# A two-layer field interaction kernel: another layout of layer 0, chunk 1's layer 0 around the first selections, sums shared by two engines, one small transfer, and two deferred low passes

## The chip, the cores and the metric

The kernel runs on all 8 cores of one Trainium2 chip, each on its own eighth of the batch, with no exchange between them. The metric is device time in microseconds of the slowest core; the profile shows one execution on the slowest core.

## What is computed

```python
# inputs (1024, 32, 64): batch b, field m, dim d.   W0 (128, 32*32), W1 (128, 64*32)
h = x0 = inputs
for i in range(2):
    z = einsum('bhd,bmd->bhmd', h, x0).reshape(batch, H * M, dim)
    out = relu(einsum('bcd,oc->bod', z, W[i]) + b[i][None, :, None])
    if i == 0: h = out[:, :64]; finals.append(out[:, 64:])
    else:      finals.append(out)
return sum(concatenate(finals, axis=1), axis=-1)      # (1024, 192)
```

All in float32. Layer 0 is symmetric: the product of fields a and q needs to be made once, with the sum of its two weights.

## The kernel before

**Chunks and tiles.** A core has 128 batch rows times 64 dims = 8192 columns, in 16 chunks of N = 512. A contraction is a sum over tiles of 128 partitions (products of two fields) by 512 columns, accumulated in one PSUM bank. Layer 1 of a chunk has 16 tiles in 4 groups (1, c, i); layer 0 has one group (0, c, 0) of 4 tiles and a remainder of pairs. Products are made on VectorE: one operand is broadcast over the tiles (the a rows for layer 0, `p_ps[:, i]`, the spread rows of h, for layer 1), the other is `qv`, the four q rows and a v row of each partition. They go to `z`, a ring of RING = 4 groups.

**Three passes or one.** A tile is multiplied either in float32 (`float_tiles`, L626 to L632; each such matmul leaves two records in the trace) or split: ScalarE rounds z to float32r (`zh`, L301), GpSimd takes the difference (`zl`, L456), and TensorE runs three float32r matmuls, high by high, high by low weights (`high_tiles`), low by high (`low_tiles`). `L0_POOL_LOWS` and `L1_POOL_LOWS` (L55, L56) say for each group how many tiles are split in this way; `L1_PLACE_LOWS` (L57) says where the fourth tile is also split, with its product made in place in `p_ps` (L503), rounded by ScalarE (L304) and differenced by VectorE (L508). The weights are split alike into w0h, w0l, w1h, w1l (L376, L444, L368, L449).

**Layer 0.** Outside the head (`contract0`) three tiles come from z; the fourth, and a remainder of 40 field pairs (a field with itself or with others of its block of four, `PAIRS`), are made in place in `au_ps`, which ScalarE filled from `au` (`fetch`, L294), rounded together into `pair_h` (L311) and differenced by `low_pair` (L512, L513). The remainder's three passes lie side by side in one tile, so that one matmul with `wuv` does them. In the head (chunks 0 to 2, HEAD = 3, `head_contract`) everything is float32, with the pairs as a fifth matmul.

**The start.** Chunk 0's rows come from 32 fields by selections: seven float32r matmuls (`pick_head_fields`) with 0/1 matrices `picks`. h of chunks 0 and 1 is spread by selections too (`pick_p`: four matmuls with the rounded h, four with its rest, `low_h`); from chunk 2 on by transfers (`spread_h`). The layer 0 weights arrive in three pieces, two copies each, which GpSimd adds (L442). Three matmuls of 512 zero columns run ahead (WARM_UP).

**Order.** Every engine's queue is written out by hand and runs in order; waits are semaphores. `order()` puts group (0, 1, 0) before (1, 0, 2), (0, 2, 0) before (1, 1, 0), (0, 3, 0) before (1, 1, 2), and (0, c + 3, 0) after (1, c, 3). A product waits for `group_done` of the group four before it. SP issues the loads: x0, weights, w1 in four pieces, then for each chunk `au` (a and u rows), the q rows straight from `fields`, the v rows, and the spread of h. GpSimd's queue issues b0, b1, takes and hpicks. ScalarE makes `relu_h` (h from out0), `sums0` (eight activations with an accumulated sum of 64 columns each, L321) for the other half of layer 0's outputs, and `relu1`, whose result VectorE reduces (`sums1`, L538). TensorE may overwrite out0 only after both `h_ready` and `sum0_ready`.

Of the kernel before, what the change touches and what calls it, by code (L numbers as in the profile page):

```python
# [5 lines left out]
F32 = mybir.dt.float32  # L6
F32R = mybir.dt.float32r
# [11 lines left out]
FIELD_SLOTS = 4  # L19
RING = 4  # L20
HEAD = 3
WARM_UP = 3
W0_PIECES = [slice(0, 1), slice(1, 3), slice(3, 5)]
# [3 lines left out]
HEAD_PLACES = [(0, 2), (1, 0), (1, 2)]  # L27
# [4 lines left out]
PAIRS = 40  # L32
COPY1, COPY2, COPY3 = [(0, 0, 40)], [(40, 0, 24), (104, 24, 16)], [(64, 0, 40)]
# [21 lines left out]
L0_POOL_LOWS = [0] * 4 + [1, 0] * 5 + [1, 3]  # L55
L1_POOL_LOWS = [[0, 0, 3, 3], [3, 1, 3, 3]] + [[3, 3, 3, 3]] * 10 + [[3, 3, 3, 1], [3, 2, 3, 3], [2, 2, 2, 3], [3, 1, 3, 3]]  # L56
L1_PLACE_LOWS = [[0, 0, 0, 0]] * 2 + [[1, 1, 0, 0]] + [[1, 0, 0, 1], [0, 0, 0, 0]] * 4 + [[1, 0, 0, 1], [0, 0, 0, 1], [1, 0, 1, 1], [1, 0, 1, 0], [0, 1, 1, 1]]  # L57


def build(nc, fields, spread, spread_v, picks, hpicks, w0, w1, takes, b0, b1, outT):  # L60
# [21 lines left out]
    with ExitStack() as ctx:  # L82
# [9 lines left out]

        qv = sb("qv", [P, FIELD_SLOTS, 5, N])
        au = sb("au", [P, 2, 2, N])
# [4 lines left out]
        pair_h = sb("pair_h", [P, 2, N], F32R)  # L99
        pair_l = sb("pair_l", [P, N], F32R)  # L100
        h_high, h_low = pair_h[0:H, 0], pair_h[0:H, 1]
        hpicks_r = pair_l[0:H].rearrange("p (t o) -> p t o", o=P)

        h = sb("h", [H, 2, N])
        p_sb = sb("p_sb", [P, 2, 4, N])
        r1 = sb("r1", [P, N])

        head_pairs = [h[0:PAIRS, c % 2] for c in range(HEAD)]

        staged = [p_sb[:, s].rearrange("p i n -> p (i n)") for s in range(2)]  # L110
        staged_w0 = staged[0][:, 0:10 * P].rearrange("p (t s o) -> p t s o", s=2, o=P)
        x0 = staged[0][0:H, 10 * P:14 * P]
        picks_sb = staged[1][0:H, 0:7 * P].rearrange("p (t o) -> p t o", o=P)
        x0_r = zl[0:H, 3, 2]
        picks_r = zl[0:H, 3, 0:2].rearrange("p t n -> p (t n)")[:, 0:7 * P].rearrange("p (t o) -> p t o", o=P)
        w0f = sb("w0f", [P, 5, P])
        w0h = sb("w0h", [P, 5, P], F32R)
        w0l = sb("w0l", [P, 5, P], F32R)
        wuv_low = sb("wuv_low", [P, P])
        wuv = sb("wuv", [P, P], F32R)  # L120
# [3 lines left out]
        takes_sb = sb("takes_sb", [P, 2])  # L124
        b0_sb = sb("b0_sb", [P, 1])
        b1_sb = sb("b1_sb", [P, 1])
# [4 lines left out]
        au_ps = ps("au_ps", [P, 2, N])  # L131
# [9 lines left out]
        hpicks_loaded = sem("hpicks_loaded")  # L141
# [3 lines left out]
        u0_picked = sem("u0_picked")  # L145
        v0_picked = sem("v0_picked")
        a0_copied = sem("a0_copied")
        u0_copied = sem("u0_copied")
# [7 lines left out]
        qv_loaded = [sem(f"qv_loaded{s}") for s in range(FIELD_SLOTS)]  # L156
        au_loaded = [sem(f"au_loaded{s}") for s in range(FIELD_SLOTS)]
# [5 lines left out]
        head_pairs_ready = sem("head_pairs_ready")  # L163
        au_ready = sem("au_ready")
# [6 lines left out]
        pair_ready = sem("pair_ready")  # L171
        pair_h_ready = sem("pair_h_ready")
        pair_l_ready = sem("pair_l_ready")
# [4 lines left out]
        first_group_half_ready = sem("first_group_half_ready")  # L178
        p_ready = sem("p_ready")
        r1_ready = sem("r1_ready")  # L180
        sum0_ready = sem("sum0_ready")
# [11 lines left out]
        def qv_count(c):  # L193

            return 16 * 2 * (c // FIELD_SLOTS + (fields_of(c) > 0))

        def au_count(c):

            return 16 * (c // FIELD_SLOTS + (0, 2, 2, 1)[fields_of(c)])

        def p_spread_count(c):

            return 16 * (c // 2)

# [5 lines left out]
        def _(sp):  # L210
            def load_q(c):
                rows = bass.AP(fields.tensor, c * 32 * N, [[0, 16], [4 * N, 8], [1, 4 * N]])
                sp.dma_start(qv[:, fields_of(c), 0:4].rearrange("p j n -> p (j n)"), rows).then_inc(qv_loaded[fields_of(c)], 16)

            def load_head(c):
                if c == 2:

# [560 lines left out]
```

## Time and profile before

| | us |
|---|---|
| median of 2 timed runs | 272.64 (272.51 to 272.76) |
| profiled execution | 275.13 |
| its span, first to last instruction, slowest core | 273.3 |
| spans of the eight cores | 269.1 to 273.3 |
| TensorE, VectorE, ScalarE, GpSimd busy | 263.1, 237.7, 223.8, 230.4 |
| moved by DMA | 43.97 MB |

Busy time is that of an engine's instructions; TensorE's is pipelined, so that a busy TensorE is not one at its peak, and the spacing of the starts tells what a matmul costs.

### The profile page before, as it was taken

What the parts mean: (1) busy time and instruction counts of PE and PEld (TensorE: products, weight loads), DVE (VectorE), ACT (ScalarE), POOL (GpSimd) and SP (SyncE); (2) the same over time, 40 slices, a digit from 0 to 9 for tenths busy, and PEclk for the clock granted to TensorE, in tenths of its full rate; (3) what the DMA queues carried; (4) which work ended last, traced back from release to release, by engine and by line L of the source; (5) the groups of instructions that cost most, each with busy time, mean ns of one, the idle gap of its engine ahead of it and who ended that gap; (6) DMA issues with size and microseconds to landing.
All of it is one profiled execution on the core that took longest, in us unless ns stands there. A gap on an engine that the chain in (4) does not pass through costs nothing.

```text
span 273.3 us, 2888 instructions; the slowest of 8 cores (269.1 to 273.3 us)
## 1 busy us (share of the span) xinstructions
PE 263.1 (96%) x907; PEld 171.3 (63%) x907; DVE 237.7 (87%) x191; ACT 223.8 (82%) x445; POOL 230.4 (84%) x85
## 2 busy tenths in 40 slices
PE   7689999999899999999999999999999999999994
PEld 3233464566657667677767766677667766876763
DVE  2419869996999999999999999999999999999771
ACT  2444283889999999999999999999999999989461
POOL 3217672694989999999999999999999999998992
PEclk9876999999999999999999999999999999999999
DMA  4897596668988977979797877899786853240000
GB/s 115 206 272 160 145 230 163 138 184 170 271 203 223 184 209 161 243 174 190 198 185 207 191 191 173 213 174 244 154 180 142 189 117 67 62 96 2 0 0 10
DMA packets 16055, 43.97 MB, mean 161 GB/s; under 512 B 1928, under 2 KB 2248, under 8 KB 14120
## 3 DMA queue, kind: packets, MB, share of 16 engines
q1 hardware_dynamic: 15784, 43.42, 68.1%
q10 hardware_dynamic: 80, 0.23, 0.3%
q0 software_dynamic: 176, 0.13, 0.2%
q8 instruction: 7, 0.11, 0.2%
q14 instruction: 8, 0.07, 0.1%
HBM read 29.00 MB, written 0.10 MB: 106 GB/s over the span
## 4 chain that ended last, share of the span: by engine, by line
PE 75%; DVE 7%; POOL 5%; ACT 5%; DMA 3%; issue 3%; SPq 0%; ACTq 0%
PE out L631 23%; PE out L643 15%; PE out L637 14%; PE out L638 14%; POOL zl L456 5%; DVE z L497 5%; DMA p_sb<-w 3%; PE out L621 3%; ACT out L321 2%; ACT zh L301 1%; PE p_ps L604 1%; PE p_ps L601 1%; PE out L699 1%; PE out L693 1%; PE out L692 1%
## 5 line engine op out<-in xcount | busy, mean ns | idle before, releaser
L456 POOL TENSOR_TENSOR zl<-z,zh 128x1536 fp32r<-128x1536 f32 (+2 forms) x69 | 217.0, 3176 | 21.6 <-ACT zh L301 20.8
L497 DVE TENSOR_TENSOR z<-p_ps,qv 128x2048 f32<-128x2048 f32 (+1 forms) x63 | 130.9, 2102 | 0.0
L301 ACT ACTIVATE zh<-z 128x1536 fp32r<-128x1536 f32 (+2 forms) x69 | 92.3, 1345 | 16.2 <-DVE z L497 15.9
L637 PE MATMUL out<-zh,w1h 128*128 128x512 f32 x197 | 79.2, 402 | 0.0
L638 PE MATMUL out<-zh,w1l 128*128 128x512 f32 x197 | 77.1, 391 | 0.0
L643 PE MATMUL out<-zl,w1h 128*128 128x512 f32 x197 | 71.3, 473 | 1.8 <-POOL zl L456 1.8
L631 PE MATMUL out<-z,w1f 128*128 128x512 f32 x118 | 60.2, 610 | 0.1
L643 PEld LDWEIGHTS out<-zl,w1h 128*128 128x128 f32 x197 | 36.5, 188 | 28.7 <-issue 16.8
L637 PEld LDWEIGHTS out<-zh,w1h 128*128 128x128 f32 x197 | 37.0, 188 | 11.2 <-issue 2.8
L638 PEld LDWEIGHTS out<-zh,w1l 128*128 128x128 f32 x197 | 37.0, 188 | 9.0 <-issue 1.0
L321 ACT ACTIVATE out<-out,b_sb 64x64 f32<-64x64 f32 x128 | 35.3, 276 | 0.4
L631 PEld LDWEIGHTS out<-z,w1f 128*128 128x128 f32 x118 | 22.9, 195 | 12.1 <-issue 8.3
L333 ACT ACTIVATE p_ps<-p_sb 128x1024 f32<-128x1024 f32 x28 | 28.6, 1020 | 0.3
L631 PE MATMUL out<-z,w0f 128*128 128x512 f32 x60 | 27.7, 592 | 0.0
L474 DVE TENSOR_TENSOR z<-au_ps,qv 128x1536 f32<-128x1536 f32 x13 | 22.8, 1754 | 4.6 <-PE out L643 4.6
L321 ACT ACTIVATION_READ_ACCUMULATOR out<-out,b_sb 64x1 f32 x128 | 25.4, 198 | 0.2
L363 ACT ACTIVATE r<-out,b_sb 128x512 f32<-128x512 f32 x16 | 10.9, 681 | 11.5 <-PE out L643 11.5
L631 PEld LDWEIGHTS out<-z,w0f 128*128 128x128 f32 x60 | 11.3, 189 | 9.8 <-issue 8.9
L508 DVE TENSOR_TENSOR zl<-p_ps,zh 128x512 fp32r<-128x512 f32 x21 | 14.3, 681 | 2.8 <-ACT zh L304 2.8
L479 DVE TENSOR_TENSOR au_ps<-au_ps,qv 128x1024 f32<-128x1024 f32 x13 | 15.9, 1223 | 0.0
L621 PE MATMUL out<-z,w0f 128*128 128x512 f32 x24 | 12.8, 678 | 2.4 <-POOL w0f L442 2.2
L538 DVE TENSOR_REDUCE sum<-r 128x8 f32<-128x512 f32 x16 | 10.8, 676 | 4.8 <-ACT r L363 4.8
(70 smaller groups left out, 204.0 us busy)
## 6 DMA issues: line engine op xcount, KB each, us to landing
qv<-fields SPq DMA_DIRECT2D x15, 1024.0 KB, 10.0
p_sb<-h SPq DMA_DIRECT2D x56, 256.0 KB, 4.4
au<-spread SPq DMA_DIRECT2D x13, 512.0 KB, 4.8
qv<-spread_v SPq DMA_DIRECT2D x13, 256.0 KB, 9.8
w1f<-w SPq DMA_DIRECT2D x4, 256.0 KB, 9.5
p_sb<-w SPq DMA_DIRECT2D x2, 256.0 KB, 8.7
au<-spread SPq DMA_DIRECT2D x2, 256.0 KB
p_sb<-picks ACTq DMA_DIRECT2D x1, 224.0 KB, 3.7
```

Source lines behind the costliest of these rows:

```text
L301: nc.scalar.activation(zh[:, slot(item), some], z[:, slot(item), some], ACT.Copy).then_inc(zh_ready, 1)
L321: last = nc.scalar.activation(row, row, ACT.Relu, bias=b0_sb[H:P], accum_out=sum0[H:P, c * BPC + b:c * BPC + b + 1])
L333: nc.scalar.activation(p_ps[:, some], p_sb[:, c % 2, some], ACT.Copy).then_inc(p_ready, 1)
L456: nc.gpsimd.tensor_tensor(zl[:, slot(item), some], z[:, slot(item), some], zh[:, slot(item), some].bitcast(F32), ALU.subtract).then_inc(zl ...
L474: nc.vector.tensor_tensor(z[:, slot(item), 0:3], au_ps[:, 0].unsqueeze(1).to_broadcast([P, 3, N]), qv[:, fields_of(c), 0:3], ALU.mult).the ...
L479: nc.vector.tensor_tensor(au_ps[:], au_ps[:], qv[:, fields_of(c), 3:5], ALU.mult).then_inc(pair_ready, 1)
L497: nc.vector.tensor_tensor(z[:, slot(item), 0:n], p.unsqueeze(1).to_broadcast([P, n, N]), q[:, 0:n], ALU.mult).then_inc(z_ready, 1)
L621: last = nc.tensor.matmul(out0[:], w0f[:, j], z[:, slot(item), j], start=j == 0, stop=False)
L631: last = nc.tensor.matmul(out, w[j], z[:, slot(item), j], start=opens and j == 0, stop=closes and j == tiles[-1])
L637: nc.tensor.matmul(out, wh[j], zh[:, slot(item), j], start=opens and j == 0, stop=False)
L638: nc.tensor.matmul(out, wl[j], zh[:, slot(item), j], start=False, stop=False)
L643: last = nc.tensor.matmul(out, wh[j], zl[:, slot(item), j], start=False, stop=closes and j == tiles[-1])
```

## The change

**Layout of layer 0.** A partition now has a field `center` and four `leaves`, the fields at cyclic distance 1 to 16 from it, so that all pairs of different fields are in four tiles (the distance of 16 once), and the remainder is the 32 squares. Rows are stored as center and four leaves side by side, 5 x 512 values a partition, in one buffer `qa` with FIELD_SLOTS = 5, loaded by one transfer a chunk. Layer 1 uses the same leaves, with W1 reordered. The squares are made by ScalarE's Square: `fetch` is now a Copy of 512 columns into `a_sq_ps[:, 0]` and a Square of 512 columns into `a_sq_ps[:, 1]`; the in-place product on VectorE is of 512 columns instead of 1024. Their weights are a tile of their own, `w0_squares`.

**The head.** HEAD = 2. Squares of chunks 0 and 1 are split too (Square, rounding, difference of 32 rows) and take one float32r matmul. Chunk 0 has five selections. `picks` and `hpicks` are one transfer of 8-bit values, widened in the kernel. Chunk 1's rows come in three pieces; its layer 0 goes to a PSUM bank of its own, two tiles ahead of the selections of h of chunk 0 and two behind. Chunk 2 goes the way of all later chunks. The first group of layer 1 is made by one product instruction instead of two.

**Sums.** In chunks 0, 5, 8, 9, 10, 11 and 13 (`ACT_SUMS0`) ScalarE sums as before; in the other nine `relu_h` covers all 128 rows and VectorE reduces the upper 64 of them.

**Small transfer, order.** b0, b1 and takes are one transfer on SP; GpSimd's queue issues none. WARM_UP is 512, 512 and 256 columns. Layer 1 splits 207 tiles instead of 197, layer 0 outside the head 14 of 42 instead of 9 of 39. `L1_LATE` defers the low passes of (1, 0, 2) and (1, 3, 2) into the next group. The last group's three differences are made by VectorE instead of GpSimd.

```diff
-FIELD_SLOTS = 4
+FIELD_SLOTS = 5
-HEAD = 3
-WARM_UP = 3
-W0_PIECES = [slice(0, 1), slice(1, 3), slice(3, 5)]
+HEAD = 2
+WARM_UP = [512, 512, 256]
+W0_PIECES = [slice(0, 1), slice(1, 3), slice(3, 4)]
-HEAD_PLACES = [(0, 2), (1, 0), (1, 2)]
+HEAD_PLACES = [(0, 0), (1, 0), (1, 2)]
-L0_POOL_LOWS = [0] * 4 + [1, 0] * 5 + [1, 3]
-L1_POOL_LOWS = [[0, 0, 3, 3], [3, 1, 3, 3]] + [[3, 3, 3, 3]] * 10 + [[3, 3, 3, 1], [3, 2, 3, 3], [2, 2, 2, 3], [3, 1, 3, 3]]
-L1_PLACE_LOWS = [[0, 0, 0, 0]] * 2 + [[1, 1, 0, 0]] + [[1, 0, 0, 1], [0, 0, 0, 0]] * 4 + [[1, 0, 0, 1], [0, 0, 0, 1], [1, 0, 1, 1], [1, 0, 1, 0], [0, 1, 1, 1]]
+L0_POOL_LOWS = [0, 0, 1, 0, 3, 0, 2, 0, 1, 0, 1, 0, 1, 1, 1, 3]
+L1_POOL_LOWS = [[0, 1, 3, 3], [2, 2, 3, 3], [3, 3, 2, 3], [3, 4, 2, 3], [2, 3, 3, 3], [3, 3, 3, 3], [3, 3, 3, 3], [3, 3, 3, 3], [3, 3, 3, 3], [3, 3, 3, 3], [3, 3, 3, 3], [3, 3, 3, 3], [3, 3, 3, 1], [3, 2, 3, 3], [2, 2, 2, 3], [3, 1, 3, 3]]
+L1_PLACE_LOWS = [[0, 0, 0, 0], [0, 0, 1, 1], [0, 0, 0, 1], [1, 0, 0, 1], [1, 0, 1, 0], [1, 0, 1, 0], [1, 0, 0, 1], [1, 0, 0, 1], [1, 0, 1, 0], [1, 0, 0, 1], [1, 0, 1, 1], [1, 0, 0, 1], [0, 1, 0, 1], [1, 0, 1, 1], [1, 0, 0, 1], [0, 1, 1, 1]]
+ACT_SUMS0 = [0, 5, 8, 9, 10, 11, 13]
...
+            sp.dma_start(small_sb[:], small).then_inc(small_loaded, 16)
+            sp.dma_start(w0f[:, 4], w0_squares).then_inc(w0_squares_loaded, 16)
+            sp.dma_start(qa[:, 1, 0:2], rows[1, :, 0:2]).then_inc(rows1_piece_loaded[0], 16)
+            sp.dma_start(qa[:, 1, 2:3], rows[1, :, 2:3]).then_inc(rows1_piece_loaded[1], 16)
+            sp.dma_start(qa[:, 1, 3:5], rows[1, :, 3:5]).then_inc(fields_loaded[1], 16)
             load_w1(0)
...
             load_w1(3)
+            load_fields(2)
...
+            load_fields(5)
+            for c in range(CHUNKS - 2):
                 spread_h(c + 2)
+                if c > 0 and c + FIELD_SLOTS < CHUNKS:
+                    load_fields(c + FIELD_SLOTS)
...
-                nc.scalar.activation(au_ps[:], au[:, c % 2], ACT.Copy).then_inc(au_ready, 1)
+                nc.scalar.activation(a_sq_ps[:, 0], qa[:, fields_of(c), 0], ACT.Copy).then_inc(a_ready, 1)
+                nc.scalar.activation(a_sq_ps[:, 1], qa[:, fields_of(c), 1], ACT.Square).then_inc(squares_ready, 1)
...
+                act.wait_ge(q0_used, 1)
+                head_square(0, p_ps[:, 0])
+                act.wait_ge(w0_squares_loaded, 16)
+                nc.scalar.activation(w0h[:, 4], w0f[:, 4], ACT.Copy).then_inc(wsq_high_ready, 1)
...
-                nc.vector.tensor_tensor(au_ps[:], au_ps[:], qv[:, fields_of(c), 3:5], ALU.mult).then_inc(pair_ready, 1)
+                nc.vector.tensor_tensor(a_sq_ps[:, 0], a_sq_ps[:, 0], qa[:, fields_of(c), 4], ALU.mult).then_inc(last_ready, 1)
+                nc.vector.tensor_reduce(sum0[H:P, c * BPC:(c + 1) * BPC], h[H:P, c % 2].rearrange("p (b d) -> p b d", d=DIM), AX_X, ALU.add).then_inc(sum0_dve_ready, 1)
...
+            low_square(0)
+            square_weights()
+            for k in range(2):
+                dve.wait_ge(rows1_piece_loaded[k], 16)
+                head_products(1, slice(k, k + 1)).then_inc(z01_piece_ready, 1)
             low_h(0)
+            dve.wait_ge(fields_loaded[1], fields_count(1))
+            head_products(1, slice(2, 4)).then_inc(z_ready, 1)
...
             pick_head_fields()
+            first_contract()
+            head_contract(1, range(2))
+            pick_p(0)
+            head_contract(1, range(2, 4))
```

## Rows read from the trace of the kernel before

**Rows 1.** Spans and granted clocks of two of the cores.

```profile
core 3: 270.4 us, clock 0.994
core 7: 273.3 us, clock 0.981
```

**Rows 2.** Stretches of core 7: length, busy PE, PEld, DVE, ACT, POOL, clock, DMA share, GB/s.

```profile
6.24:21.46 15.22, 11.81 (x25) 5.27 (x26) 5.13 (x8) 7.43 (x22) 3.40 (x4) 0.80 0.94 237
21.46:35.02 13.56, 13.56 (x26) 5.54 (x26) 11.69 (x6) 3.90 (x7) 9.94 (x5) 0.85 0.63 149
35.02:48.08 13.06, 13.06 (x41) 7.11 (x40) 11.62 (x7) 8.37 (x22) 6.28 (x3) 1.00 0.79 194
48.08:67.90 19.82, 19.31 (x65) 11.76 (x64) 17.39 (x15) 17.98 (x46) 13.60 (x6) 1.00 0.75 167
67.90:96.87 28.97, 27.70 (x104) 18.82 (x103) 28.71 (x26) 28.26 (x56) 27.83 (x9) 1.00 0.92 220
...
142.12:172.09 29.97, 29.97 (x112) 20.86 (x112) 28.73 (x23) 28.63 (x56) 29.16 (x10) 1.00 0.80 193
```

**Rows 3.** The same view of core 3, first selection to first layer 1 matmul.

```profile
6.36:18.83 12.47, 9.20 (x25) 4.18 (x26) 5.13 (x8) 7.14 (x20) 3.16 (x4) 0.99 0.98 233
```

**Rows 4.** Chain that ended last: start us, length us, what.

```profile
101.75 0.86 PE out L631 x2
102.61 0.70 PE out L643 x3
...
268.97 0.92 PE out L643 x4
```

**Rows 5.** The page's groups of instructions: TensorE, records and mean ns.

```profile
L637 PE MATMUL out<-zh,w1h 128*128 128x512 f32 x197 | 79.2, 402 | 0.0
...
L631 PE MATMUL out<-z,w1f 128*128 128x512 f32 x118 | 60.2, 610 | 0.1
...
L631 PE MATMUL out<-z,w0f 128*128 128x512 f32 x60 | 27.7, 592 | 0.0
```

**Rows 6.** Timeline of core 7, TensorE, the second weight piece.

```profile
11.54 4.54 PE L621 MATMUL out<-z,w0f 128*128 128x512 f32 x6 [2.23 <-POOL w0f L442]
```

**Rows 7.** Timeline of core 0, GpSimd, differences of w1.

```profile
19.68 2.50 POOL L449 TENSOR_TENSOR w1l<-w1f,w1h 128x512 fp32r<-128x512 f32 x2 [1.66 <-ACT w1h L368]
```

**Rows 8.** Timeline of core 7, VectorE and GpSimd.

```profile
39.23 3.97 DVE L467 TENSOR_TENSOR h<-au,qv 40x512 f32<-40x512 f32 x1
...
22.42 7.47 POOL L449 TENSOR_TENSOR w1l<-w1f,w1h 128x512 fp32r<-128x512 f32 x4 [1.68 <-ACT w1h L368]
...
37.84 4.81 POOL L456 TENSOR_TENSOR zl<-z,zh 128x1536 fp32r<-128x1536 f32 x1 [1.85 <-ACT zh L301]
...
261.55 6.94 POOL L456 TENSOR_TENSOR zl<-z,zh 128x1536 fp32r<-128x1536 f32 x2 [0.42 <-ACT zh L301]
```

**Rows 9.** Groups by shape on core 7: busy us, mean ns, idle before.

```profile
L456 POOL TENSOR_TENSOR zl<-z,zh 128x1536 fp32r<-128x1536 f32 x56 | 196.4, 3532 | 19.0 <-ACT zh L301 18.2
L497 DVE TENSOR_TENSOR z<-p_ps,qv 128x2048 f32<-128x2048 f32 x42 | 94.8, 2279 | 0.0
L301 ACT ACTIVATE zh<-z 128x1536 fp32r<-128x1536 f32 x56 | 82.5, 1481 | 15.6 <-DVE z L497 15.5
...
L497 DVE TENSOR_TENSOR z<-p_ps,qv 128x1536 f32<-128x1536 f32 x21 | 36.7, 1747 | 0.0
...
L321 ACT ACTIVATE out<-out,b_sb 64x64 f32<-64x64 f32 x128 | 35.3, 276 | 0.4
...
L321 ACT ACTIVATION_READ_ACCUMULATOR out<-out,b_sb 64x1 f32 x128 | 25.4, 198 | 0.2
...
L479 DVE TENSOR_TENSOR au_ps<-au_ps,qv 128x1024 f32<-128x1024 f32 x13 | 15.9, 1223 | 0.0
...
L503 DVE TENSOR_TENSOR p_ps<-p_ps,qv 128x512 f32<-128x512 f32 x21 | 14.6, 693 | 0.3
...
L338 ACT ACT_TABLE_LOAD x1 | 1.3, 1283 | 1.3 <-PEq L772 1.3
```

## Prediction: what binds, what each part is worth, and what else could happen

> **What bounds the kernel now.** I read the spans of the cores first, then stretches of the slowest core, then the chain that ended last, then durations by form. The profiled execution is 275.1 us: a span of 273.3 us on core 7 and 1.8 us around it. Core 3, like the others, spans about 270 us [rows 1], so the two timed runs (median 272.64 us) are what an ordinary core plus 1.8 gives. Core 7 is 3 us longer before its layer 1 begins: the stretch from the first selection matmul to the first layer 1 matmul is 15.22 us there and 12.47 us on core 3 [rows 2, 3].
>
> In the stretches the reader is to see TensorE: from 96.87 us on it never stops (29.97 of 29.97 us in the one shown), with VectorE at 28.73, ScalarE 28.63 and GpSimd 29.16 [rows 2]. The chain of waits says the same: TensorE pieces, a two-record float32 tile 0.86 us (call it F), three float32r matmuls 0.70 us, so R = 0.231 us each, and the last low pass starts at 268.97 us [rows 4]. Two chunks of steady work hold 89 R and 11 F = 20.6 + 9.5 = 30.0 us, which is the stretch. A tile written as three R costs 0.69 instead of 0.86.
>
> Counting the kernel by its lists: 693 R and 104 F. Layer 1 has 197 split tiles and 59 float ones (118 records), layer 0 outside the head 30 float ones (60 records) [rows 5]. At these prices that is 160.1 + 89.4 = 249.5 us. From the first selection (6.24 us) to the end of TensorE (269.9) there are 263.7 us, so 14.2 us are lost. Where: 6.24 to 21.46 us holds 15 R and 5 F = 7.8 us of work in 15.2, lost 7.4; 21.46 to 35.02 holds 13 F = 11.2 in 13.6, lost 2.4 (granted clock 0.85: part of it ran at the lower of the two levels); 35.02 to 48.08: 26 R + 7 F = 12.0 in 13.1, lost 1.0; 48.08 to 67.90: 41 R + 11 F = 18.9 in 19.8, lost 0.9; 67.90 to 96.87: 88 R + 7 F = 26.3 in 29.0, lost 2.6; nothing after [rows 2]. An ordinary core loses 11 in all.
>
> **TensorE's work.** Selections 7 to 5: -2 R = -0.5. Two head chunks close with one R instead of one F: -1.3. Chunk 2 leaves the head: 5 F become 2 F + 7 R, -1.0. Layer 1 splits 207 tiles instead of 197: -1.7. Layer 0 splits 4 more outside chunk 2: -0.7. New total 742 R + 85 F = 171.4 + 73.1 = 244.5 us, 5.0 us less. This is on the path wherever TensorE is the bound, so I take all of it.
>
> **The head.** Selections still start near 6.2 us: the warm-up is 256 columns shorter, but it had ended just when the operands were ready. Five selections, first tile at 8.2. The next tile waits for the summed weights; on core 7 TensorE stood 2.23 us for that, until 11.54 [rows 6]. Before, what the queues carried until the third piece was 1.1 MB (fields 0.13, picks 0.22, hpicks 0.13, weights 0.64) plus part of the layer 1 weights; now 0.13 + 0.07 + 0.51, then squares' weights 0.06. At the 237 GB/s of that stretch [rows 2] 0.4 MB is 1.7 us; I take 1.2 us earlier, second tile at 9.8 us. Three F to 12.4, one R: layer 0 of chunk 0 is done at 12.8. The squares' weights must be there by then: one copy on ScalarE and two small VectorE operations, about 1 us after landing near 10.2. Then ScalarE: two selections' copies of 1.0, the hpicks copy 0.6, rounding at 13.0 to 13.7, relu to 14.3.
>
> Here the order pays: two F of chunk 1 (rows of 0.51 MB needed by 13 us) run at 13.2 to 15 while the rounding goes on. Their products stand on VectorE ahead of low_h(0), so a late first piece would hold that too. Selections 15.0 to 16.9, two F and the closing R to 19.4, first layer 1 product on VectorE in between (16.1 or behind the chunk 1 products, 17.3 to 19.5). Layer 1 starts at 19.5 with chunk 1's layer 0 behind it; 6.2 to 19.5 holds 1.2 + 7.3 + 1.9 = 10.4 us of work: 2.9 lost instead of 7.4.
>
> Next, tile group (1,0,1) now splits a tile and waits for the second w1l. ScalarE rounds w1 at 18.7 to 21.0 (behind the squares and the 2.4 us of sums0(0)); GpSimd's differences take 1.25 us each when undisturbed, as two did on core 0 [rows 7], instead of the 1.87 (7.47 for four) beside VectorE's two-SBUF products of chunk 1 [rows 8]. They are done at 24.5; the wait is nothing, group ends 26.2. The low pass of (1,0,2) is put into (1,0,3), so its GpSimd pass (25.8 to 29.3) is not awaited. Carrying every queue on in this way (VectorE 2.20 and 1.66 per product, 0.60 per single, ScalarE 1.40 per three, GpSimd 3.51) [rows 9] I find TensorE at the end of (1,1,1) at 43.6, of (1,1,3) at 52.7, of (1,2,3) at 67.5 us, with each GpSimd pass landing 0 to 2 us ahead. What makes this possible is that ScalarE no longer spends 8 x (0.28 + 0.20), 2.4 us with overlap, on sums of chunks 1 to 4 [rows 9]; VectorE takes a reduction of 512 columns instead, priced like a single, 0.6 to 0.69. The fields of chunk 2 are behind 2.1 MB plus 1.0 MB of w1: 4.4 MB at 0.23 per us from 0.6 MB at 6 us is 22.5 us, and ScalarE asks at 26. SP's queue has no more au loads with waits; load c+5 stands behind spread_h(c+2), needed 30 us later.
>
> VectorE's 40-row pair product of chunk 2 took 3.97 us (the 128-row single takes 0.69) while a GpSimd pass ran, and that pass took 4.81 instead of 3.5 [rows 8, 9]; both go with chunk 2's departure from the head. The Trainium skill, SBUF — State Buffer, Who interferes with whom, says that a VectorE instruction with two SBUF inputs contends with a GpSimd one that reads SBUF; by it chunk 1's products and the last low pass, which moves to VectorE, could each wait one pass. The trace agrees on the first kind. By that rule the last pass could cost up to 3.5 us; by the rows, the GpSimd passes that began at 261.55 end the earlier one near 265.1 [rows 8], when that product's rounded copy is just ready, so nothing.
>
> **Lost time after.** Head 2.9; one stretch at the lower clock 1.7 (core 3's mean of 0.994 over 270.4 us is 1.6 us [rows 1]; core 7 had more); middle 0.4 until 67 us. Then balance, below, 2.0. Sum 7.0 against 14.2: -7.2. Four POOL-issued transfers also go; nothing waited on them, nothing is gained. The rest after 269.9 us stays (relu, reduction, store: 3.4 us).
>
> **Steady balance.** For the stretch 142 to 172 us: TensorE 29.97 - 0.3 = 29.7. VectorE: two more places at 2 x 0.60 - 0.54 each, +1.3; pair product 1.23 to 0.69 twice, -1.1; one reduction +0.6: 29.6. GpSimd 29.16 unchanged. ScalarE: one block of sums less (-2.4), two single copies more (+1.0): 27.2. A neighbouring pair (chunks 6, 7) has VectorE at 30.2 against 29.7. Over chunks 4 to 13 the sums are TensorE 148.0 by the lists; VectorE 29.6, 30.2, 29.0, 29.7 and 30.9 by pairs, 149.4; GpSimd's 126 tiles at 29.16/25 each, 147.0: three engines within 2%. Bounds: 0 if the ring of four hides it, 5 if bubbles of 0.4 a chunk remain; I take 2.0, nearer the trace, where GpSimd at 29.16 of 29.97 cost TensorE nothing.
>
> **Sum.** 273.3 - 5.0 - 7.2 = 261.1, plus 1.8 = 262.9 us, say 263.0; against the median 272.64 a ratio of 0.965.
>
> **Rivals.** (A) As above, 0.73; its own range 260 to 266.5. (B) The three engines in balance cannot all run: VectorE's ring waits come on top, 0.5 us in each of 13 chunks = 6.5 instead of 2.0: 267.5. For it: VectorE over TensorE in half of the pairs. Against: nothing lost before at 97%. 0.13. (C) First loads late: squares' weights land with their 128 short rows after 13 us, or the chunk 1 rows after 16. ScalarE and VectorE stand in order behind them; 3 us late is 266, 5 us is 268. SP's issue was blocked before at this depth. 0.09. (D) Other side: ScalarE's Square needs another table than Copy and Relu. The load took 1.28 us [rows 9]; twice per fetch is 2.6 us in chunks 2 to 15. Where ScalarE keeps the sums its 14.3 + 0.3 a chunk becomes 17.2: 2.4 over TensorE's 14.8 in six chunks, 14 us more: 277 us. It decides once loads come in more than one chunk in three. 0.05. The Trainium skill, ScalarE activation tables: per-element evaluation and per-set limits, What a function is on this engine, has functions of different sets one load apart and of one set none; the trace shows one load for Copy and Relu and cannot tell for Square.
>
> A gives faster; of B and C together 0.05 is faster and 0.16 within 2% (about what a measurement of this kernel can tell from no change: below 267.2 or not), 0.01 slower; D is slower. So faster 0.78, same 0.16, slower 0.06. The range 260.0 to 268.0 leaves out D and the ends of B and C.
>
> **What would show it.** TensorE's first layer 1 matmul near 19.5 us on an undisturbed core (before 18.8 to 21.5, but now with chunk 1's layer 0 done); (1,2,0) begun near 57 us instead of 67.9; one ACT_TABLE_LOAD; TensorE idle under 0.5 us per chunk after 70 us; GpSimd's w1l passes at 1.3 us. Wrong if TensorE idles on zl or z from chunk 3 on (B), if the wait before (0,1) or the selections names a DMA (C), or if the clock stays at its lower level for long in the first 30 us.

## The result: every execution at 282 us, and the profile after

The changed kernel takes 282.46 us (median of 11 runs, 282.35 to 282.63). Its ratio to the kernel before is 1.03, with an interval of 1.0227 to 1.0373: slower, where 263.0 us was predicted and the range ended at 268.0. To read the ratio one must know that the kernel before ran at about 290 us in six of the ten runs of this comparison, which puts its median over all ten at 289.87 us, and that the ratio sets the changed kernel beside the other four, at 272.51 to 276.3 us.

The cores and the page of the changed kernel, the first lines of its parts 1 and 2 (engines; slices of the span):

```profile
core 3: 279.8 us, clock 0.891
core 5: 280.7 us, clock 0.891
```

```profile
span 280.7 us, 2813 instructions; the slowest of 8 cores (279.8 to 280.7 us)
...
PE 274.3 (98%) x918; PEld 188.8 (67%) x918; DVE 247.5 (88%) x225; ACT 212.8 (76%) x336; POOL 226.7 (81%) x84
...
PEclk9988888888888888888888888999999999999999
```

Before, the cores stood at 0.981 to 0.994 [rows 1]. Now TensorE is busier and the granted clock is below full in slices 3 to 25 of 40. The stretches of core 5 answer to [rows 2], with the same columns:

```profile
6.02:19.19 13.17, 12.88 (x33) 6.54 (x33) 10.08 (x13) 11.13 (x31) 5.22 (x6) 0.90 0.98 274
19.19:30.00 10.81, 10.81 (x26) 5.30 (x24) 10.81 (x5) 6.75 (x9) 10.81 (x7) 0.81 0.94 323
30.00:61.90 31.90, 31.90 (x102) 21.96 (x102) 28.79 (x26) 20.84 (x25) 22.34 (x9) 0.81 0.40 95
61.90:100.00 38.10, 38.10 (x125) 27.02 (x124) 33.74 (x32) 31.09 (x49) 31.46 (x11) 0.81 0.56 157
100.00:150.00 50.00, 50.00 (x164) 35.64 (x163) 45.09 (x41) 37.38 (x55) 42.08 (x13) 0.81 0.52 137
190.00:240.00 50.00, 48.90 (x189) 34.90 (x188) 48.98 (x46) 44.27 (x64) 47.94 (x18) 1.00 0.45 115
```

The level is 0.81, between the full clock and half of it. It is granted on all eight cores from about 12 us to about 174 us. In it TensorE never stops and the others have room: VectorE 45.09 and GpSimd 42.08 in 50 us, against 48.98 and 47.94 at full clock. TensorE issues 164 matmuls in 50 us, against 189. The start, in TensorE's timeline:

```profile
6.02 0.79 PE L616 MATMUL out<-zl 64*128 64x512 f32 x1
6.61 1.42 PE L618 MATMUL p_ps<-zl 64*128 64x512 f32 x4
8.32 3.67 PE L642 MATMUL out<-z,w0f 128*128 128x512 f32 x8 [0.28 <-DVE z L576]
11.52 0.70 PE L646 MATMUL out<-zh,wsq 128*128 128x512 f32 x1
12.12 2.34 PE L655 MATMUL a_sq_ps<-z,w0f 128*128 128x512 f32 x4
...
19.19 4.37 PE L726 MATMUL out<-z,w1f 128*128 128x512 f32 x8
...
27.85 0.43 PE L673 MATMUL out<-zh,w1h 128*128 128x512 f32 x1
28.11 0.43 PE L674 MATMUL out<-zh,w1l 128*128 128x512 f32 x1
28.38 0.43 PE L673 MATMUL out<-zh,w1h 128*128 128x512 f32 x1
```

All four tiles of chunk 0 run without a pause from 8.32 us, eight records in 3.67. Before, TensorE stood 2.23 us ahead of the second on core 7 [rows 6], 1.48 on core 3, and 0.16 to 0.82 on the other six; core 6 had the shortest pause:

```profile
9.90 2.84 PE L621 MATMUL out<-z,w0f 128*128 128x512 f32 x6 [0.16 <-POOL w0f L442]
```

Now GpSimd adds all three pieces of the weights between 6.10 and 7.93 us. From 12.1 us on, four records of chunk 1 take 2.34 us instead of 1.98, and in layer 1 the float32r matmuls start 0.26 us apart instead of 0.231. Layer 1 itself begins at 19.19 us (predicted 19.5), so the head did what it should, and the time goes after it.

Not every core is caught. In the 12 executions of the changed kernel the cores go by pairs (0 and 1, 2 and 3, and so on): 37 of 48 pairs have a clock of 0.89 and a span near 280.4, the other 11 are at 1.00 and a median of 263.6 us. Each execution has at least one of the former, and the slowest core sets the time.

The start tells the two kinds of pairs apart. Three profiles of this kernel (this one and those of its two further runs below) show 12 pairs. In the nine at 0.89 both cores run the eight records of chunk 0 in 3.67 us; in each of the three at full clock one core takes 4.86 to 4.94, though the view gives its clock as 1.00 there. Core 1, of a pair at full clock, and core 7, of the pair at 0.89, in the last of them:

```profile
8.45 4.89 PE L642 MATMUL out<-z,w0f 128*128 128x512 f32 x8
```

```profile
8.31 3.67 PE L642 MATMUL out<-z,w0f 128*128 128x512 f32 x8 [0.34 <-DVE z L576]
```

The spans fit. The slowly starting cores span 263.6 to 263.7 us and their partners 261.4 to 262.2, and in all 21 pairs at full clock, of 22 executions, one core spans 263.6 us or more.

### The profile page after: what moved, and what is told of

Read it like the earlier page. It is cut to its first block, busy times and chain, and to the rows that moved or that the text cites. A ratio compares the mean times of both kernels' runs of the same rounds, so it can differ in the third digit from the quotient of the medians.

```text
span 280.7 us, 2813 instructions; the slowest of 8 cores (279.8 to 280.7 us)
## 1 busy us (share of the span) xinstructions
PE 274.3 (98%) x918; PEld 188.8 (67%) x918; DVE 247.5 (88%) x225; ACT 212.8 (76%) x336; POOL 226.7 (81%) x84
## 4 chain that ended last, share of the span: by engine, by line
PE 73%; DVE 10%; POOL 7%; ACT 7%; issue 3%; ACTq 0%
PE out L679 14%; PE out L726 14%; PE out L673 13%; PE out L674 13%; PE out L667 8%; POOL zl L477 7%; DVE z L512 4%; ACT zh L302 3%; PE out L763 2%; PE a_sq_ps L655 2%; PE out L642 1%; DVE z L490 1%; PE out L758 1%; PE out L757 1%; PE out L751 1%
## 5 line engine op out<-in xcount | busy, mean ns | idle before, releaser
L477 POOL TENSOR_TENSOR zl<-z,zh 128x1536 fp32r<-128x1536 f32 (+3 forms) x71 | 216.9, 3081 | 32.0 <-ACT zh L302 32.0
L512 DVE TENSOR_TENSOR z<-p_ps,qa 128x1536 f32<-128x1536 f32 (+1 forms) x64 | 128.4, 2018 | 5.4 <-PE out L679 3.1
L302 ACT ACTIVATE zh<-z 128x1536 fp32r<-128x1536 f32 (+3 forms) x72 | 94.5, 1321 | 10.6 <-DVE z L512 5.1
L490 DVE TENSOR_TENSOR z<-a_sq_ps,qa 128x1536 f32<-128x1536 f32 x14 | 24.6, 1754 | 7.4 <-PE out L679 7.4
L667 PE MATMUL out<-z,w0f 128*128 128x512 f32 x56 | 29.7, 664 | 0.0
L378 ACT ACTIVATE r<-out,small_sb 128x512 f32<-128x512 f32 x16 | 11.0, 686 | 18.0 <-PE out L679 18.0
L518 DVE TENSOR_TENSOR p_ps<-p_ps,qa 128x512 f32<-128x512 f32 x32 | 22.2, 694 | 0.5
L305 ACT ACTIVATE zh<-p_ps 128x512 fp32r<-128x512 f32 x32 | 18.8, 588 | 4.8 <-DVE p_ps L518 4.8
L316 ACT ACTIVATE tail_h<-a_sq_ps 128x1024 fp32r<-128x1024 f32 x14 | 14.4, 1025 | 6.8 <-DVE a_sq_ps L495 5.2
L324 ACT ACTIVATE h<-out,small_sb 128x512 f32<-128x512 f32 (+1 forms) x15 | 10.2, 683 | 10.5 <-PE out L758 10.4
L332 ACT ACTIVATE out<-out,small_sb 64x64 f32<-64x64 f32 x56 | 15.4, 275 | 0.2
```

The source lines that it names most:

```text
L302: nc.scalar.activation(zh[:, slot(item), some], z[:, slot(item), some], ACT.Copy).then_inc(zh_ready, 1)
L477: nc.gpsimd.tensor_tensor(zl[:, slot(item), some], z[:, slot(item), some], zh[:, slot(item), some].bitcast(F32), ALU.subtract).then_inc(zl ...
L490: nc.vector.tensor_tensor(z[:, slot(item), 0:3], a_sq_ps[:, 0].unsqueeze(1).to_broadcast([P, 3, N]), qa[:, fields_of(c), 1:4], ALU.mult).t ...
L512: nc.vector.tensor_tensor(z[:, slot(item), 0:n], p.unsqueeze(1).to_broadcast([P, n, N]), q[:, 0:n], ALU.mult).then_inc(z_ready, 1)
L518: nc.vector.tensor_tensor(p_ps[:, i], p_ps[:, i], qa[:, fields_of(c), 4], ALU.mult).then_inc(place_ready, 1)
L667: last = nc.tensor.matmul(out, w[j], z[:, slot(item), j], start=opens and j == 0, stop=closes and j == tiles[-1])
```

## The experiments

Theories. **V**: in the changed kernel real values are multiplied at full clock without a pause from 8 us on, and the 0.81 stretch follows from that. **P**: the dense pace does it, whatever the values. **D**: the denser transfers of the start do it. **L**: it is luck of the chip, unrelated to the kernel. **W**: too short a warm-up. In the expectations from the fifth on, S stands for the pace or the place alone, which is P here. What is counted in each run is the pairs of cores with a mean clock under 0.93 ("low"). The first four kernels ran on one chip, beside the kernel before: 275.41 us once and 289.9 to 291.36 in six executions, 9 of 28 pairs low (mean clock 0.89, span 288.1 us in the median), the other cores spanning 270.3.

**The changed kernel again** (no edit).

> The changed kernel itself, beside the others of this call. Its trace had a mean granted clock of 0.89 on all eight cores (0.81 from 12 to 174 us) and a span of 280.7 us, where the kernel before had 0.98 to 0.99 and 270. Theory P (TensorE's lack of a pause in its first 12 us brings the 0.81 stretch): most cores again at 0.89, spans 280, 282.4 us. Theory D (the denser transfers at 10 to 30 us, up to 323 GB/s, bring it): the same. Theory L (chance of the execution, not the kernel): some executions with every core at 0.99 and 263 to 266 us.

282.43 us (282.28 to 283.57), 13 of 16 pairs low. The other six cores span 262.9 us in the median. It is no accident of one chip, and 17.4 us lie between a low core (280.3) and one at full clock.

**A pause ahead of the second tile**, as long as before.

```diff
+                    if j == 1:
+                        pe.wait_ge(q0_copied, 2)
```

> The changed kernel, but TensorE's second tile of chunk 0 also waits for the two ScalarE copies of chunk 0's rows, so that TensorE pauses some 2.4 us near 9 to 11.5 us as the kernel before did. Nothing else changes. Theory P: most or all cores keep a granted clock near 0.99, spans 264 to 266, about 267 us, in most executions. Theory D: transfers are the same, so 0.89 remains on most cores, spans 282, 284 us. Theory L: as often as in the unchanged one.

269.29 us (269.28 to 269.33), no pair of 16 low. In TensorE's timeline the pause is the bracket:

```profile
8.31 1.10 PE L644 MATMUL out<-z,w0f 128*128 128x512 f32 x2 [0.35 <-DVE z L576]
11.54 5.49 PE L644 MATMUL out<-z,w0f 128*128 128x512 f32 x6 [2.12 <-ACT qa L363]
```

Idling 2.12 us made the kernel 13.1 us faster. The pause has a price of its own: after it the granted clock of this core is 0.50, the lower of the two levels, and the next six records took 5.49 us (2.74 at full clock). In this profile each pair has one core that resumed slowly (4.54 to 5.49 us) and one that did not (2.84), so this run alone does not tell whether the pause or the slow core of each pair kept the clock up.

**No warm-up matmuls** (`WARM_UP = []`).

> The changed kernel without the three zero matmuls ahead, so that TensorE is idle until 6 us and its clock rises later. Theory P: the clock rises some us later, the selections and first tiles run at half speed (2 to 4 us more), and the 0.81 stretch is gone or rarer: 266 to 268 us. Theory D: 0.81 stretch remains, 283 to 286 us.

265.95 us in the median of five (three at 265.67 to 265.95, two at 282.62 and 291.58), 2 of 20 pairs low and a third at 0.946. The first tiles ran slowly:

```profile
7.30 6.48 PE L642 MATMUL out<-z,w0f 128*128 128x512 f32 x8
```

Eight records in 6.48 us instead of 3.67, 4.99 to 6.48 on the eight cores: the same values at the pace of the lower level or partly so, though the view gives the clock as 1.00 here too, and the stretch is rare. So the missing 256 warm-up columns (W) are not the cause; less warm-up helps.

**The kernel before, with its pause filled by zeros**: four float32 matmuls on a zero tile between the first two tiles.

```diff
+                        if j == 1:
+                            pe.wait_ge(a0_copied, 1)
+                            for _ in range(4):
+                                nc.tensor.matmul(out1[:], r1[:, 0:P], r1[:], start=True, stop=True)
```

> The kernel before, with four float32 matmuls on zeros (into a bank that is free then) between the first and second tile of chunk 0, so that TensorE does not pause at 9 to 11.5 us. They add at most 1 us of path. Theory P: the 0.81 stretch comes on more cores and in more executions than in the kernel before: 288 to 292 us. Theory D: transfers are those of before, so it is as the kernel before in the same call.

275.45 us (275.28 to 275.68), no pair of 16 low. All eight cores of the profile run the six records behind the fill in 2.74 us. The pace of the changed kernel's start, in the kernel before, brings nothing of the kind: P fails. The fill runs past the pause and costs 2.6 us of span (272.9 against 270.3).

The next four ran on a chip where all four profiles show short stretches at 0.81 again and again, the first of them beginning between 16 and 48 us; the kernel before took 287.18 us there (283.96 to 290.93, 13 executions) with mean clocks of 0.90 to 0.93. The changed kernel itself was not among them.

**The same fill on real values**: `w0f[:, 0]` and `z[:, 0, 0]` in place of `r1` in the edit above.

> The kernel before with the same four filling matmuls as e4_before_filled, at the same place, but on real weights and products instead of zeros (their result is not used). Theory V (float32 matmuls on real values, at full clock and without pause from 8 us on, bring the 0.81 stretch; zeros at the same pace do not): 0.89 on most cores, spans 290, about 292 us. Theory S (it is the pace or the position in time, values do not matter): as with zeros, all cores at 0.985 to 0.994, 275 us.

288.45 us (286.4 to 290.54), ratio 1.0084 (1.0038 to 1.013). Inconclusive here; repeated below.

**Zeros in chunk 0**: tiles 2 to 4 of chunk 0's layer 0 multiply a zero tile, so that part of chunk 0's result is left out.

```diff
-                    last = nc.tensor.matmul(out0[:], w0f[:, j], z[:, 0, j], start=j == 0, stop=False)
+                    last = nc.tensor.matmul(out0[:], w0f[:, j], (z[:, 0, j] if j == 0 else r1[:]), start=j == 0, stop=False)
```

> The changed kernel, but tiles 1 to 3 of chunk 0's layer 0 multiply zeros instead of the products (that part of the sum is left out, so chunk 0's outputs are not the reference's); every wait and every duration is the same. Theory V: no 0.81 stretch or a rare one, spans 261 to 264, about 265.5 us. Theory S: as the changed kernel, 0.89 on most cores, 282.4 us.

274.92 us, ratio 0.9604 (0.9541 to 0.9668).

**Three zero matmuls between the first and second tile**, nothing left out.

```diff
+                    if j == 1:
+                        pe.wait_ge(a0_copied, 1)
+                        for _ in range(3):
+                            nc.tensor.matmul(out1[:], r1[:, 0:P], r1[:], start=True, stop=True)
```

> The changed kernel with three float32 matmuls on zeros (2.6 us) between the first and second tile of chunk 0, full result. Theory V: real work at full clock starts later, as in e2_pause, but no idle time lets the clock fall to its lower level: all cores near 1.0, spans 264 to 265, about 266.5 us, under e2_pause's 269.3. Theory S, by pace: 0.89 on most cores, 284 us.

276.11 us (274.26 to 285.34, the last with two pairs at 0.88), ratio 0.9631 (0.9565 to 0.9696).

**A long warm-up** (`WARM_UP = [512] * 6`).

> The changed kernel with six zero matmuls of 512 columns ahead instead of 1280 columns in all, which holds the selections back by some 2.5 us; behind them the head is unchanged and as dense. If the limit looks at what happens by about 12 us of the run: no 0.81 stretch or a rare one, 266 to 267 us. If it follows some 3.5 us of dense real work wherever that lies: 0.81 stretch from about 14.5 us, 284 to 285 us.

276.12 us (275.73 to 276.7), ratio 0.9641 (0.9574 to 0.9709). On this chip all three variants of the changed kernel give 275 to 276 us, also the long warm-up, which keeps the real values and has their first tile at 11.80 us instead of 8.32. That says little without the changed kernel beside it, so the decisive ones were repeated on a third chip; the long warm-up was not, and its question stays open. There the kernel before took 275.31 once and 289.78 to 290.87 in six executions, 8 of 28 pairs low.

**The changed kernel, a third time** (no edit).

> The changed kernel, the control for this call: e5 to e8 ran on a chip where the kernel before too has a mean granted clock of 0.91 to 0.93 on every core, in short stretches of 0.81 from about 48 us on, and cannot tell about the stretch from 12 to 174 us. On a chip like that of e1 to e4: 0.89 on most cores, 282.4 us. On one like that of e5 to e8: 0.92 to 0.94 everywhere, 275 to 277 us, against 284 to 291 of the kernel before.

282.42 us (282.22 to 282.5), 17 of 24 pairs low.

**The three zero matmuls again.**

> As e7_zero_fill (three float32 matmuls on zeros between the first and second tile of chunk 0). On a chip like that of e1 to e4, theory V (real values at full clock and without pause from 8 us on bring the long stretch): near 1.0 on all cores, spans 264 to 265, 266.5 us; theory S (pace alone): 0.89, 284 us.

266.68 us (266.63 to 268.11), no pair of 16 low, every core between 263.7 and 266.3 us. This kernel computes everything and is under both, at 275.31 and 282.42 here. Its start keeps TensorE as busy as the changed kernel's:

```profile
9.25 2.74 PE L639 MATMUL out<-r 128*128 128x512 f32 x6
11.83 2.74 PE L646 MATMUL out<-z,w0f 128*128 128x512 f32 x6
```

**Zeros in chunk 0 again** (part of chunk 0 left out).

> As e6_zeros_in_chunk0 (tiles 1 to 3 of chunk 0 multiply zeros, that part of the sum is left out; same pace). On a chip like that of e1 to e4, theory V: near 1.0 on all or nearly all cores, 265.5 us. Theory S: 0.89 on most, 282.4 us.

265.53 us (265.43 to 265.92), no pair of 16 low. Instruction for instruction this is the changed kernel, transfers too, at the same times; only what three tiles multiply differs. Two pairs of its profile have both cores at full pace from 7.4 to 8.0 us on (2.74 us for the six records on zeros), so that slow starts do not explain it. P and D fail, and so does L: 30 of 40 pairs were low in these two further runs of the changed kernel.

**The kernel before, filled with real values, again.**

> As e5_before_filled_data (the kernel before with four float32 matmuls on real values in TensorE's pause at 9 to 11.5 us). On a chip like that of e1 to e4, theory V: the long stretch on most cores in every execution, 290 to 292 us, where zeros in the same place (e4) gave 275.4 in every one. Theory S: 275 us as with zeros.

294.34 us (294.11 to 294.4), all 16 pairs low. Stretches of its slowest core, columns as in [rows 2]:

```profile
core 4 of [0, 1, 2, 3, 4, 5, 6, 7], span 292.6 us
...
100.00:150.00 50.00, 50.00 (x162) 35.20 (x161) 41.22 (x31) 41.18 (x73) 42.20 (x14) 0.81 0.70 165
185.00:235.00 50.00, 50.00 (x187) 34.90 (x187) 48.12 (x40) 47.31 (x92) 47.90 (x16) 1.00 0.78 180
```

Four matmuls in the kernel before, at one place: on zeros 0 of 16 pairs low, on real values 16 of 16, with the same 0.81 to about 175 us. The two ran on two chips, on which the kernel before had 9 and 8 of 28 pairs low. This carries the changed kernel's loss over to a kernel with nothing else of the change, and V holds.

The next four ran on a fourth chip: before at 273.08 to 275.61 in four executions and 290.26 to 291.4 in three, 4 of 28 pairs low. They ask which part of the change removed the pause, and what the other terms are worth once the clock is full.

**The weights later**: the first two w1 pieces are requested behind the first weight piece instead of behind all of them.

```diff
+                if k == 0:
+                    load_w1(0)
+                    load_w1(1)
...
-            load_w1(0)
-            load_w1(1)
```

> The changed kernel with the first two pieces of w1 (0.5 MB each) requested right after the first piece of the layer 0 weights, so that the second and third piece arrive later; nothing is added to TensorE. If the early arrival of these pieces is what let chunk 0's tiles run without a pause, TensorE now stands 2 to 4 us between the first and the second tile, no core shows the long stretch at 0.81, and the time is 265 to 269. If not the missing pause but some other part of the change brings 0.81, it stays: 282 us or more, with the pause in the timeline.

267.31 us (267.07 to 269.06), no pair of 16 low. The pause is back, 0.55 to 1.99 us on seven of the cores (the eighth starts its tiles slowly instead):

```profile
8.32 1.10 PE L643 MATMUL out<-z,w0f 128*128 128x512 f32 x2 [0.46 <-DVE z L577]
10.66 4.36 PE L643 MATMUL out<-z,w0f 128*128 128x512 f32 x6 [1.24 <-POOL w0f L460]
```

So it is the earlier weights (fewer and smaller transfers ahead of them) that closed the pause, and by the order of two transfers it is there again, with a time like that of the kernel with the added pause (269.29). That no pair was low is weaker evidence here than there, as the changed kernel was not run on this chip and low pairs were rarer on it.

**One zero matmul instead of three** (`range(1)`).

> The changed kernel with one float32 matmul of zeros (0.86 us) between the first and the second tile, instead of three. If 0.86 us of zeros, or of delay, ahead of the tiles of real values is enough, no core shows the long stretch at 0.81 and the time is 264.5 to 265.5, 1.7 us under that with three. If it takes the longer fill, some pairs of cores show 0.81 from 12 us to 174 us, and the time is 282.

265.61 us in the median of four: 264.81, 264.97, 266.25 and 298.2. The last has two pairs low, at 0.845 and 0.816 over the whole run, lower than the 0.89 of the stretch. Cores at full clock span 262.8 us in the median, 1.7 less than with three (264.5). The time is what the smaller fill was to give, but one execution of four is lost, and not at the rival's 282 us.

**ScalarE keeps all sums** (three zeros, `ACT_SUMS0 = list(range(16))`).

> The changed kernel with the three zero matmuls between the first and the second tile (266.7 us on another chip, all cores at clock 1.00), and the sums of layer 0's upper half made by ScalarE in all 16 chunks, as before the change. My steps: ScalarE gains 2.4 us less 1.0 us of copies in each of nine chunks, so that a pair of steady chunks has ScalarE at 31 of TensorE's 29.7; from chunk 2 to 12 ScalarE binds by 0.7 us a chunk: 5 to 9 us slower, 272 to 276. Rival (the sharing was only relief for an engine that has room): within 1 us of 266.7, and TensorE's idle time names VectorE or GpSimd and not ScalarE.

269.74 us (268.56 to 289.3, the last with one pair low). Cores at full clock span 266.3 us: 1.8 us more, not 5 to 9. The direction is right and the size is not.

**The split lists of before** (three zeros; `L0_POOL_LOWS`, `L1_POOL_LOWS`, `L1_PLACE_LOWS` as before the change).

> The changed kernel with the zero matmuls, and with the lists of split tiles of the kernel before. By the prices 0.231 and 0.86 us TensorE's work grows by 10 splits of layer 1 and 4 of layer 0 at 0.17 each: 2.4 us. If TensorE binds throughout, 269.1 us. Rival (three engines in balance): fewer splits relieve ScalarE, GpSimd and VectorE, the 0.5 us that TensorE loses in a chunk go, and the time is 266 to 267.

265.55 us (264.83 to 266.34), no pair of 16 low, span 262.3 in the median: 2.2 us less, with 2.4 us more work on TensorE. The rival holds.

Two more, on a fifth chip: before 272.61 to 275.55 in six of seven executions, 1 of 28 pairs low.

**Three zeros, third time**, the base for the last group.

> The changed kernel with three zero matmuls between the first and the second tile, once more: the base for the runs with another sum sharing (269.7 us) and with the split lists of before (265.6 us). If the differences to these are of the kernels and not of the chip: 266.7 us, spans of 263.7 to 264.8 us, clock 1.00.

267.55 us (266.77 to 268.17), no pair of 16 low, ratio 0.9766 (0.9706 to 0.9826). The median span, 264.5, is the same as on the third chip, so the comparisons of the last group stand.

**One zero matmul and the old lists.**

> One zero matmul instead of three, and the lists of split tiles of the kernel before. If the two effects add (1.7 us of TensorE time given back at the start; with the old lists TensorE is the bound, so all of it shows): 263.1 to 263.9 us, which is below both kernels. Rival (the start is not what binds on the undisturbed cores, the loads or VectorE's queue are): 264.8 us, as with three. If one zero matmul is too little in this kernel, some pairs of cores at 0.81 for a long stretch and 282 us.

264.02 us in the median of four: 263.07, 263.12, 264.92 and 302.58 (two pairs at 0.82); ratio 0.9639 (0.9545 to 0.9733). The effects add: 260.9 us in the median of the full-clock cores. Part 4 of the page, the chain that ended last, first for one zero matmul with the new lists and then with the old:

```profile
DVE 47%; ACT 19%; PE 14%; POOL 8%; issue 8%; DMA 2%; SPq 0%; ACTq 0%; DVEq 0%
```

```profile
PE 70%; DVE 10%; POOL 5%; ACT 3%; issue 2%; ACTq 0%
```

With three zeros it is the same: VectorE has 48% with the new lists, TensorE 69% with the old. The stretch from 60 to 100 us of the first two, in the same order:

```profile
60.00:100.00 40.00, 38.44 (x143) 26.04 (x142) 38.75 (x38) 34.01 (x52) 36.87 (x13) 1.00 0.62 168
```

```profile
60.00:100.00 40.00, 39.88 (x151) 28.01 (x150) 39.64 (x33) 34.20 (x50) 37.99 (x13) 1.00 0.62 175
```

With the new lists the chain runs over VectorE and TensorE waits 1.6 of 40 us; with the old it waits 0.1. Splitting 14 more tiles took 2.4 us of work off TensorE and put 5.0 us of busy time on VectorE (242.9 against 237.9 over the run), 7.7 on ScalarE and 5.1 on GpSimd.

## Why the prediction was wrong

**The clock, the step that failed.** "One stretch at the lower clock 1.7" under lost time after was taken from core 3's mean of 0.994. It assumed that the only reduced level was the one seen at the start of the kernel before, and that a denser start could only shorten it. Instead there is a level of 0.81 for 162 us. A float32r matmul takes 0.2625 us there instead of 0.231 and a float32 tile 1.05 instead of 0.86; a group of 9 of the one and 1 of the other is 3.41 against 2.94, so the work of 162 us would have taken 140 at full clock: 22 us. In the spans 17.4 show (280.4 against 263.0). The other 5 I put down to waits that the slower TensorE covers. Of these 2.5 us are seen: between 20 and 173 us of one execution TensorE never stands on core 6, at 0.81, and stands 2.5 us on core 0, at full clock. The rest is argued. The text named "the clock stays at its lower level for long in the first 30 us" as what would make it wrong, but gave it no chance and no price.

The Trainium skill, TensorE: Matmul & The Clock Gate, Part 1: The HAM clock gate, has a third state of 13/16, a current limit that comes when three cores of a die run dense matmuls, takes the whole die, holds while the load lasts, and is not set off by zeroed operands. It belonged among the rivals and was not weighed there: mean clocks of 0.98 and more on all cores of the profile of before ([rows 1] has two of them) seemed to leave it no room. The runs agree with the page on the level (0.81) and on the operands (0 of 16 pairs against 16 of 16). They differ in two things, and there the measurement decides: in one execution cores 0 and 1 of a die are at 1.00 and cores 2 and 3 at 0.89, and from 174 us on full clock is granted under the same load.

**The head: right in place, and the cause of the loss.** The text booked the earlier second tile ("second tile at 9.8 us") as a gain. It came earlier still, at about 9.2 on core 5 by the spacing of the records, and with that the cores run real values without the pause of before. That pause is no full protection: the kernel before has 90 of 112 pairs at full clock and 22 low, and its pause was under 1 us on six of the eight cores of its profile. The zeros in it, which put the remaining real tiles off to 12.6 us or later, gave 0 of 16. The profile of before showed one execution in which all cores had escaped, and nothing in it told of the other kind.

**On the cores left at full clock** the milestones hold. Core 0 in the third run of the changed kernel (span 261.9 us, clock 1.000) in its timeline and stretches:

```profile
8.00 3.67 PE L642 MATMUL out<-z,w0f 128*128 128x512 f32 x8 [0.56 <-DVE z L576]
...
17.80 2.74 PE L726 MATMUL out<-z,w1f 128*128 128x512 f32 x6
```

```profile
5.99:17.80 11.81, 11.25 (x32) 5.59 (x32) 9.45 (x13) 10.06 (x29) 4.16 (x4) 1.00 0.99 294
17.80:51.63 33.83, 33.54 (x114) 20.83 (x112) 32.14 (x27) 25.91 (x32) 29.74 (x13) 1.00 0.59 176
51.63:66.75 15.12, 15.12 (x58) 10.55 (x57) 14.93 (x15) 11.36 (x14) 13.94 (x6) 1.00 0.80 235
```

| step | predicted us | core 0 |
|---|---|---|
| (1, 0, 0) begins | 19.5 | 17.80 |
| (1, 1, 3) ends | 52.7 | 51.63 |
| (1, 2, 3) ends | 67.5 | 66.75 |
| TensorE's lost time | 7.0 | 8.0 |
| span | 261.1 | 261.9 (median of such cores 263.0) |

**But the parts of the 8.0 are others than those of the 7.0.** TensorE runs from 5.99 to 258.49 us on this core, 252.5 us for 244.5 of work. The head lost 1.4 (11.81 us less 10.4 of work) instead of 2.9, the lower clock nothing instead of 1.7, and middle and balance together 6.6 instead of 2.4. So errors in both directions nearly cancelled, and the near hit of 261.1 is in part luck. Of the 8.0 us TensorE stands in 4.4; in the rest its matmuls start further apart than the two prices say. "I take all of it" for the 2.4 us of the 14 extra splits fails: taking them out again made the kernel 2.2 us shorter (264.5 to 262.3, and 262.8 to 260.9). That is 4.3 to 4.6 us of waits for 2.4 us of work, so rival B, three engines in balance, was closer than its 0.13; the text's own sums had VectorE at 149.4 us over TensorE's 148.0. One wait is larger than the rest: in (1, 3, 1) TensorE stands 1.25 us, until 76.22 us on core 0, behind the only GpSimd pass of four tiles.

**Single prices**, from the profile of the changed kernel:

```profile
L290 ACT ACTIVATE a_sq_ps<-qa 128x512 f32<-128x512 f32 x14 | 8.3, 590 | 0.0
L561 DVE TENSOR_REDUCE sum<-h 64x8 f32<-64x512 f32 x9 | 6.1, 682 | 0.3
...
L349 ACT ACT_TABLE_LOAD x1 | 1.3, 1283 | 1.3 <-PEq L822 1.3
```

```profile
13.61 0.68 DVE L541 TENSOR_TENSOR tail_h<-h,tail_h 64x512 fp32r<-64x512 f32 x1 [0.72 <-ACT h L324]
...
18.59 4.98 POOL L470 TENSOR_TENSOR w1l<-w1f,w1h 128x512 fp32r<-128x512 f32 x4 [0.61 <-ACT w1h L383]
...
24.83 3.94 DVE L541 TENSOR_TENSOR tail_h<-h,tail_h 64x512 fp32r<-64x512 f32 x1
```

The reduction at 0.68, Square at 0.59 with one table load (rival D is out) and w1's differences at 1.25 each came as said. The difference of h of chunk 1 was not foreseen: the same instruction takes 0.68 us at 13.61 and 3.94 at 24.83, while GpSimd runs its passes from 23.52 on. The Trainium skill, SBUF — State Buffer, Who interferes with whom, has a VectorE instruction with two SBUF inputs and GpSimd in each other's way; the trace agrees with 3.94 against 0.68 us. The prediction had applied this to the products and the last pass and missed this one, worth under 1 us here, as TensorE did not stop for it. First loads came early (rival C is out).

**The change's worth without the clock**: cores at full clock span 263.0 us in the median against 270.2, so the layout, the head and the sums do bring 7 us. Low cores span 280.4 against 288.1, 7.7 less. So the change helps at either clock and loses by how many pairs are low: 67 of 88, at least one in each of 22 executions, against 22 of 112. Sharing the sums is 1.8 of them, and the new split lists take 2.2 away.

**Open.** That a pair of the changed kernel escapes where one of its cores starts slowly is seen in three profiles and was not tested; why that core does so in one execution and not in the next, why the stretch lasts 162 us, and how much real work at the start is too much, was not measured; nor whether a later pause or a later start would do as well. With one zero matmul instead of three two executions had two pairs each at 0.82 to 0.85 for the whole run. That is another kind than the 0.89 of the long stretch, one execution each without warm-up (0.849) and with ScalarE's sums (0.875) comes near it, and whether the smaller fill has a part in it is not known.

## What to carry to other kernels

Before filling a pause in TensorE's first 12 us, look at the granted clock of all cores in several executions, as the one profile can be of an undisturbed one. If cores fall to 0.81 for long after a dense start, put a few matmuls of zeros among the first real ones, or order the loads so that a pause stays: here 2.6 us of zeros bought 15.7 (282.42 to 266.68). And where three engines are within 2% of each other, work taken from the fullest is no gain to be booked in full; try it in both directions at full clock.

## What was not expected of the hardware

That the third level of the granted clock, 0.81, is set by a few matmuls near the start. It comes to cores in pairs, lasts from about 12 or 13 to about 174 us in the changed kernel and in the kernel before with real values filled in, and depends on the values that TensorE multiplied before it: four matmuls on zeros 0 of 16 pairs, the same four on real values 16 of 16. In the changed kernel a pair had it where both of its cores ran chunk 0's first four tiles at full pace (9 of 9), and not where one of them ran these slowly (3 of 3). The kernel before has the same mean clock of 0.89 in 22 of 112 pairs on four chips, without a profile of such an execution. One of the five chips of the experiments behaved otherwise, with short stretches at 0.81 in all four kernels profiled there. At 0.81 a float32 tile is slowed more (1.05 against 0.86, 22%) than a float32r matmul (0.2625 against 0.231, 14%).
